# A gated recurrence: the gate's bias as a TensorE product, a gelu piece re-placed, and other filler products in the last block

## The edit

- The bias no longer goes through the activation. It is loaded as three rows (partitions 0, 32 and 64), split by DVE into three bfloat16 parts, scaled like the weights, and added by one product of `b_part` with ones for each half and block (512 columns). For half 1 this product opens the bank in step 1; for half 0 it follows in step 7.
- One part of the MLP's up product moves from step 1 to step 2.
- The second rounded gelu piece of half 1, which ran on ACT ahead of the state's tanh in step 0, is now made in step 15 of the block before, where the first already was: one piece ahead of the state's tanh, one behind it.
- Three DVE subtractions of block 1 are made ahead of the first step.
- The filler becomes three float32r products of 512 columns in place of four transposes of the identity. In block 14 it runs in steps 8, 9, 11 and 14 instead of 9 to 15.

```diff
...
         upT = sb("upT", [P, C, D])
         up_hi, up_lo = (sb(f"up_{w}", [P, C, D], F32R) for w in ("hi", "lo"))
         wz_hi, wz_lo = (sb(f"wz_{w}", [P, C, D], F32R) for w in ("hi", "lo"))
+        ones_bf = sb("ones_bf", [P, TOK], BF16)
+        b_rows, b_rest = (sb(f"b_{w}", [P, D]) for w in ("rows", "rest"))
+        b_hi, b_mid, b_part = (sb(f"b_{w}", [P, D], BF16) for w in ("hi", "mid", "part"))
         w1 = sb("w1", [P, C, D])
         ones_row = sb("ones_row", [1, P])
         w_max = sb("w_max", [P, 1])
...
         LAST = NBLK - 1
 
         QS = (2, 3, 1, 0)
+
+        FIRST_LO = ((0, 0), (0, 1), (1, 0))
 
         TAIL = ((0, SH), (SH, TB - 3), (TB - 3, TB))
 
...
                 pe.wait_ge(v_masked, 2 * n + groups[-1] + 1)
                 adapter(a1T, mlp[m], v_sb, m, groups, mlp_made)
 
+            def gate_bias(n, m, start):
+
+                if start:
+
+                    wait(pe, gate_out, 2 * TB * (n - 1))
+                pe.matmul(pre_gate[n % 2][m][:, :], b_part[:, m * P:(m + 1) * P], ones_bf[:, :],
+                          start=start, stop=False, skip_group_check=True)
+
             def gate_z_f32(m, k, half, stop=False):
 
                 pe.wait_ge(z_made, 2 * half + 2 - k)
...
             def gate_z(n, m, k, part):
 
                 made = z_lo_made if part == "hl" else z_hi_made
-                first = part == "hh" and k == 1
+
+                first = part == "hh" and k == 1 and m == 0
                 if first:
 
-                    wait(pe, gate_out, 2 * TB * (n - 1))
+                    pe.wait_ge(v_masked, 2 * (n + 1))
                 pe.wait_ge(made, 4 * (n - 1) + 2 * (2 - k))
                 parts_product(pre_gate[n % 2][m][:, :], wz_hi, wz_lo, z_hi[:, k, :], z_lo[:, k, :], m, k, part,
                               start=first)
 
             def keep_busy():
 
-                for _ in range(4):
-                    pe.transpose(mlp[1][:, 0:P], ident[:, :], ident[:, :])
+                for _ in range(3):
+                    product(mlp[1][:, :], up_hi, hid_hi[:, 0, :], 0, 0, start=True, stop=True)
 
             def side_work(s, n):
                 front, mid = n + 2 < NBLK, n + 1 < NBLK
...
                     up_base(n + 1, 1, 0, ("hh",))
                 if mid and s == 1:
                     up_base(n + 1, 1, 0, ("lh", "hl"))
-                    up_base(n + 1, 1, 1, ("hh", "lh"))
+                    up_base(n + 1, 1, 1, ("hh",))
+                    gate_bias(n + 1, 1, True)
                 if mid and s == 2:
-                    up_base(n + 1, 1, 1, ("hl",))
+                    up_base(n + 1, 1, 1, ("lh", "hl"))
                     up_base(n + 1, 0, 0, ("hh", "lh"))
                 if mid and s == 3:
                     up_adapter(n + 1, 1, (0,))
...
                     gate_z(n + 1, 1, 1, "hh")
                     gate_z(n + 1, 0, 1, "lh")
                     gate_z(n + 1, 1, 1, "lh")
+                    gate_bias(n + 1, 0, False)
                 if front and s == 8:
                     down_base(n + 2, 0, 0)
                 if front and s == 9:
...
                     m, k = (0, 1) if s == 0 else (1, 1) if s == 2 else (s - 6, 0)
                     pe.wait_ge(gate_out, 2 * s + m + 1)
                     gate_z_f32(m, k, 1)
-                if n == LAST or (not front and s > 8):
+                if n == LAST or (not front and s in (8, 9, 11, 14)):
                     keep_busy()
 
             def step(n, s):
...
                 mm = up_base_f32(m, 1)
             mm.then_inc(s_up0, 1)
             down_adapter(1, 1, banks=pre_gate[1])
+            pe.wait_ge(s_bias, 1)
+            for m in range(C):
+                gate_bias(0, m, True)
 
             pe.wait_ge(s_scaled, 2)
             for m in range(C):
                 for k in range(C):
                     pe.matmul(pre_gate[0][m][:, 0:B], wT[:, k, m * P:(m + 1) * P], condT[:, k, :],
-                              start=(k == 0), stop=False, skip_group_check=True)
+                              start=False, stop=False, skip_group_check=True)
             pe.wait_ge(s_rows, 2)
             for m in (1, 0):
                 up_adapter(0, m)
...
 
                     act.wait_ge(gate_ready[c], 2 * (TB * n + s + 1))
                     act.activation(gl[c][:, :, 0], pre_gate[n % 2][c][:, s * B:(s + 1) * B],
-                                   ACT.Tanh, bias=half_b[:, c:c + 1], scale=gate_scale).then_inc(gate_out, 1)
+                                   ACT.Tanh, scale=gate_scale).then_inc(gate_out, 1)
 
             def state_tanh(n, s):
 
...
 
             def early_side_work(s, n):
                 front, mid = n + 2 < NBLK, n + 1 < NBLK
-                if mid and n > 0 and s == 0:
-                    gelu_hi(n + 1, 1, 1)
                 if front and s == 14:
                     gelu_hi(n + 2, 0, 1)
+                if front and s == 15:
+                    gelu_hi(n + 2, 1, 0)
 
             def side_work(s, n):
                 front, mid = n + 2 < NBLK, n + 1 < NBLK
...
                 if front and s in (13, 14):
                     gelu(n + 2, 1, s - 13)
                 if front and s == 15:
-                    gelu_hi(n + 2, 1, 0)
-
+                    gelu_hi(n + 2, 1, 1)
+
+            act.wait_ge(s_zero, 1)
+            for i in range(3):
+                nc.scalar.dma_start(b_rows[32 * i:32 * i + 1, :],
+                                    b.rearrange("(a d) -> a d", a=1)).then_inc(s_b, 16)
             act.wait_ge(s_dve, VARIANCE)
             act.activation(stat[:, 3:4], stat[:, 2:3], ACT.Sqrt).then_inc(s_act, 1)
 
...
 
             def side_work(s, n):
                 front, mid = n + 2 < NBLK, n + 1 < NBLK
-                if mid and s in (0, 1):
+                if mid and s in (0, 1) and (n > 0 or (1, s) not in FIRST_LO):
                     hid_lo_piece(n + 1, 1, s)
                 if mid and s in (2, 3):
                     mask_piece(n + 1, v_made, v_masked, v_sb, pre_gate[(n + 1) % 2][0], s - 2)
...
                 ins.then_inc(s_dve, 1)
                 dve.wait_ge(s_dve, chain[0])
 
+            dve.memset(b_rows[:, :], 0.0).then_inc(s_zero, 1)
             dve.wait_ge(s_cond_in, 16)
             link(dve.tensor_reduce(stat[:, 0:1], cond_sb[:, :], AX.X, ALU.add))
             link(dve.tensor_scalar(stat[:, 1:2], stat[:, 0:1], 1.0 / D, None, ALU.mult))
...
             last.then_inc(s_cond, 1)
 
             link(dve.tensor_scalar(leak_col[:, :], cols[:, 3, :], -2.0, 2.0, ALU.mult, ALU.add))
-            link(dve.tensor_scalar(half_b[:, :], cols[:, 4, :], 0.5, None, ALU.mult))
+
+            link(dve.memset(ones_bf[:, :], 1.0))
+            link(dve.memset(b_part[:, :], 0.0))
+            dve.wait_ge(s_b, 16 * 3)
+            link(dve.tensor_copy(b_hi[:, :], b_rows[:, :]))
+            link(dve.tensor_tensor(b_rest[:, :], b_rows[:, :], b_hi[:, :], ALU.subtract))
+            link(dve.tensor_copy(b_mid[:, :], b_rest[:, :]))
+            link(dve.tensor_copy(b_part[0:1, :], b_hi[0:1, :]))
+            link(dve.tensor_copy(b_part[32:33, :], b_mid[32:33, :]))
+            link(dve.tensor_tensor(b_part[64:65, :], b_rest[64:65, :], b_mid[64:65, :], ALU.subtract))
 
             def add_bias2(i, bnk):
                 dve.wait_ge(s_wturn, i + 1)
...
             dve.wait_ge(s_scaled, 1)
             dve.tensor_scalar(wT[:, :, :].rearrange("p c n -> p (c n)"), wT[:, :, :].rearrange("p c n -> p (c n)"),
                               w_unit_col[:, 0:1], None, ALU.mult).then_inc(s_scaled, 1)
+            dve.tensor_scalar(b_part[:, :], b_part[:, :], w_unit_col[:, 0:1], None, ALU.mult).then_inc(s_bias, 1)
 
             dve.wait_ge(mid_made, 2)
             for g in range(G):
...
             for hi, lo, full in ((up_hi, up_lo, upT[:, :, :]), (wz_hi, wz_lo, wT[:, C:2 * C, :])):
                 link(dve.tensor_copy(hi[:, :, :], full))
                 dve.tensor_tensor(lo[:, :, :], full, hi[:, :, :].bitcast(F32), ALU.subtract).then_inc(s_parts, 1)
+
+            for m, half in FIRST_LO:
+                hid_lo_piece(1, m, half)
             for m in (1, 0):
                 z_piece(0, m, 0)
             for m in (1, 0):
...
             dve.wait_ge(z_made, 4)
             for c in range(C):
                 leak_h(c, condT[:, c, :], 0, 0)
-            for half in range(2):
-                hid_lo_piece(1, 0, half)
 
             for n in range(NBLK):
                 for s in range(TB):
...
```

More of the change, by code:

```diff
@@ L25, with build @@
 VARIANCE = 6
-def build(nc, x, cond, small, Wt, up, down_in, w1_in, W2, out):
+def build(nc, x, cond, small, Wt, up, down_in, w1_in, W2, b, out):
     B, D = cond.shape
@@ L94, in build @@
         stat = sb("stat", [B, 8])
[L95 to L98, removed]
+        small_sb = sb("small_sb", [P, 4 * C + C * B + 4 * C * R])
+        cols = small_sb[:, 0:4 * C].rearrange("p (i c) -> p i c", c=C)
+        condT = small_sb[:, 4 * C:4 * C + C * B].rearrange("p (c b) -> p c b", c=C)
```

(11 more changed lines are left out.)

## What the kernel has to compute

```python
# layer 0: an MLP with adapters of rank 8 generated from the conditioning
c = layernorm(cond) * gamma + beta
a1, b1, a2, b2 = split(gelu(c @ W1 + bias1) @ W2 + bias2)
mid = gelu(x @ down + (x @ a2) @ b2)
x = x + x + mid @ up.T + (mid @ b1) @ a1          # x + (x + out)

# layer 1: a gated recurrence over 256 time steps, started from cond
def step(h, z_t):
    gate = sigmoid(h @ Wh.T + z_t @ Wz.T + b)
    h_new = tanh(h * (1 - alpha) + gate * z_t)
    return h_new, h_new
x = x + scan(step, cond, x)
```

## Baseline

| | before |
|---|---|
| median of 3 runs | 446.34 us (444.94 to 446.88) |
| profiled execution | 444.28 us, span 442.6 us |
| PE matmul busy | 426.5 us (96%), 4808 instructions |
| DVE busy | 360.1 us (81%) |
| ACT busy | 298.1 us (67%) |
| chain that ended last | DVE 55%, ACT 22%, PE 14%, DMA 4%, issue 3% |
| idle of ACT before the gate tanh (L603) | 67.8 us, 46.2 of it ended by DVE L731 |
| idle of DVE before the scan (L740) | 49.8 us, all ended by ACT L603 |

### One profiled run, no edit

How to read it: one execution, slowest core, us unless ns; L and a number is a source line. 1 busy time by engine, 2 the same in 40 slices (tenths; PEclk the granted TensorE clock), 3 DMA queues, 4 the chain that set the end, 5 groups by cost and what they waited for, 6 DMA issues and landing times.

```text
span 442.6 us, 13551 instructions
## 1 busy us (share of the span) xinstructions
PE 426.5 (96%) x4808; PEld 301.3 (68%) x4808; DVE 360.1 (81%) x1824; ACT 298.1 (67%) x1736; POOL 27.9 (6%) x39
## 2 busy tenths in 40 slices
PE   6989999999999999999999999999999999998897
PEld 3447867676666767676766767676767767677685
DVE  3245888888888888888888888888888888887775
ACT  2033776767777777777777777767777777775644
POOL 2000000010101000010101010000101010000000
PEclk9999999999999999999999999999999999998955
DMA  7970236362524245362634244353635242240301
GB/s 269 423 292 9 88 96 97 97 97 97 83 55 108 47 106 87 97 97 97 97 86 75 57 105 67 97 96 97 97 97 91 61 97 44 63 84 1 48 1 50
DMA packets 11444, 42.66 MB, mean 96 GB/s; under 512 B 1488, under 2 KB 2160, under 8 KB 10352
## 3 DMA queue, kind: packets, MB, share of 16 engines
q0 software_dynamic: 4176, 15.21, 22.0%
q1 hardware_dynamic: 7200, 26.58, 17.5%
HBM read 18.19 MB, written 23.59 MB: 94 GB/s over the span
## 4 chain that ended last, share of the span: by engine, by line
DVE 55%; ACT 22%; PE 14%; DMA 4%; issue 3%; SPq 1%; DVEq 0%; ACTq 0%
DVE pre L740 24%; ACT pre L603 15%; DVE h_lo L749 9%; DVE pre L731 7%; ACT z_hi L589 5%; PE pre_gate L436 4%; DMA w<-in_W 4%; DVE z_lo L725 4%; DVE zp L703 4%; PE mlp L296 3%; DVE hid_lo L719 3%; PE mlp L364 2%; DVE u_sb L695 2%; DVE v_sb L695 2%; PE pre_gate L296 1%
## 5 line engine op out<-in xcount | busy, mean ns | idle before, releaser
L740 DVE TENSOR_TENSOR_SCAN pre<-zp,pre 128x64 f32<-128x64 f32 x512 | 121.4, 284 | 49.8 <-ACT pre L603 49.8
L603 ACT ACTIVATE pre<-pre_gate,half_b 128x32 f32<-128x32 f32 x512 | 112.5, 258 | 67.8 <-DVE pre L731 46.2
L436 PEld LDWEIGHTS pre_gate<-h_hi,wh_part 128*128 128x128 f16 x1530 | 73.9, 97 | 95.5 <-ACT h_hi L611 91.6
L436 PE MATMUL pre_gate<-h_hi,wh_part 128*128 128x32 f16 x1530 | 119.4, 179 | 3.8 <-ACT h_hi L611 3.4
L436 PE MATMUL pre_gate<-h_all,wT 128*128 128x32 f32 x510 | 106.5, 292 | 0.0
L731 DVE SCALAR_TENSOR_TENSOR pre<-h_all,leak_col,zp 128x32 f32<-128x32 f32 x510 | 105.9, 253 | 0.0
L749 DVE TENSOR_TENSOR h_lo<-h_all,h_hi 128x32 f16<-128x32 f32 x510 | 80.8, 185 | 2.7 <-ACT h_all L612 2.7
L436 PEld LDWEIGHTS pre_gate<-h_all,wT 128*128 128x128 f32 x510 | 78.3, 193 | 1.9
L611 ACT ACTIVATE h_hi<-pre 128x32 f16<-128x32 f32 x256 | 50.8, 198 | 42.3 <-DVE pre L740 42.3
L612 ACT ACTIVATE h_all<-pre 128x32 f32<-128x32 f32 x512 | 72.3, 195 | 0.0
L436 PE MATMUL pre_gate<-h_lo,wh_part 128*128 128x32 f16 x765 | 72.0, 178 | 0.0
(11 more groups left out here) (114 smaller groups left out, 469.1 us busy)
## 6 DMA issues: line engine op xcount, KB each, us to landing
xT<-in_x SPq DMA_DIRECT2D x16, 512.0 KB, 4.1
w<-in_W SPq DMA_DIRECT2D x8, 1024.0 KB, 15.7
out<-h_all POOLq DMA_DIRECT2D x15, 512.0 KB, 5.5
out<-z_hi SPq DMA_DIRECT2D x14, 512.0 KB, 4.9
out<-z_lo POOLq DMA_DIRECT2D x14, 512.0 KB, 5.3
wT<-in_Wt SPq DMA_DIRECT2D x1, 512.0 KB, 10.9
out<-yT SPq DMA_DIRECT2D x1, 512.0 KB, 2.7
down<-in_down SPq DMA_DIRECT2D x1, 256.0 KB, 2.8
```

Of the source, the lines that this page charges most:

```text
L436: return pe.matmul(pre_gate[n % 2][m][:, s * B:(s + 1) * B], weights[:, m * P:(m + 1) * P], h, start=False, stop=stop, skip_group_check=True)
L603: act.activation(gl[c][:, :, 0], pre_gate[n % 2][c][:, s * B:(s + 1) * B], ACT.Tanh, bias=half_b[:, c:c + 1], scale=gate_scale).then_inc(g ...
L740: dve.tensor_tensor_scan(pre[c].rearrange("p b j -> p (b j)"), zp[:, n % 2, c, s, :, :].rearrange("p b j -> p (b j)"), gl[c].rearrange("p ...
```

## Timing with the edit

Faster: a run takes 5.2% less time than it did.

| | before | after |
|---|---|---|
| median of 4 runs | 445.97 us (444.94 to 446.88) | 422.75 us (421.61 to 424.06) |
| ratio after/before | | 0.9481, 95% interval 0.9446 to 0.9516 |
| span of the profiled execution | 442.6 us | 419.9 us |
| gate tanh, mean of one | 258 ns | 182 ns |
| granted clock, mean of the run | 0.971 | 1.00 |

The granted clock is the share of TensorE's full clock that the chip lets through: 1.00 is its upper level (2.4 GHz), 0.50 its lower one (1.2 GHz). The changed kernel is 5.2% faster; 430 us was predicted with a range of 423 to 440, so the gain is larger than the range allowed. The page of the changed kernel: the granted clock, the chain that ended last, and the groups that answer to the earlier trace rows.

The account below looks back on a forecast made before the run. The prediction took 256 dependent steps to be bound by both gates' work on ACT and DVE, PE close behind, never bytes. Sum: 446.3 - 13 (bias) - 2.3 (clock) - 1 (gelu) = 430 us, range 423 to 440.

Parts of the forecast that it names:

- the gelu piece: Moving it away from step 0, ahead of the state tanh: perhaps 0.07 us in each of 14 blocks, 1 us saved.
- the column: Gate tanh's bias operand: dropping it saves about 63 ns per step, 16 us over 256 steps, counted as 13 us.
- the clock: PE at half speed in the last 23 us: real products probably hold full speed, counted as 2.3 us saved.
- PE's share: PE, 96% busy, gets further 512-column products in steps 1 or 2 and 7: 13 us counted instead of 16.
- twelve steps at half speed: Steps slowed near the kernel's end: 0.235 us each, 2.8 us in all.
- one slow step: In block 14: holds about 0.9 us more lost to PE's half speed.
- The start: Two bias products on PE cost about 0.4 us; the first scan, not queued behind subtractions, saves as much: zero.
- The rival in which the tanh keeps its length and the clock falls: 63 ns per step stay; three 512-column products at half speed stretch twelve last steps by 0.3 us: 450 us; slower 0.04.

## Looking back

### Why the prediction had the direction and the main cause, but too small a gain

The main cause of the 23.2 us (445.97 to 422.75 us) is the bias column of the gate tanh. With that operand alone taken away from the kernel before, the tanh fell from 258 to 182 ns and the kernel from 445.10 to 427.74 us, 17.4 us. The filler alone gave 3.5 us, the gelu piece alone 2.7 us. The three add up to 23.5 us, close to the whole change; that they do so is partly luck. With the short tanh in place the new filler is worth more (5.5 us in the last two blocks in place of 3.3 us), and the gelu piece less (step 0 falls from 1.60 to 1.50 us, not from 1.75 to 1.58 us), and the bias products take 1.1 us back.

The prediction put the time at 430 us, its range at 423 to 440 us. It had the column as the largest term, and rightly; the step that failed is the size of its terms. It priced the column at 63 ns a step where 76 ns were measured, the clock at 2.3 us where the filler alone gave 3.5 us, and the gelu piece at 1 us where it alone gave 2.7 us.

- **The column's price was taken as 63 ns; it is 76 ns.** The prediction compared the gate tanh, which writes to PSUM (258 ns), with the state tanh, which writes to SBUF without a column (195 ns). Without the column the gate tanh takes 182 ns, so it is 13 ns shorter than the state tanh for reasons other than the column, and the difference of 63 ns hid that. The two differ in where they write, in the layout of what they read and write, and in their scale (from a register, and a constant); which of these makes the 13 ns was not tested. A step is cut by as much as the tanh, 1.517 to 1.438 us where PE is not in the way (the first tanh of a pair, for which the scan waits, fell from 262 to 182 ns): 256 x 0.079 = 20 us of latency in place of the 16 us of the sum. This is the largest mis-sized term.
- The Trainium skill, page "ScalarE: Activation LUTs", section "What ACT_TABLE_LOAD costs", says that each per-partition pointer operand of an activation adds about 93 ns. The runs agree in kind and give 76 ns, and the measurement decides. The same page, section "Step-by-step: what each stage is for", calls PSUM the destination of lower latency for ScalarE; 182 ns into PSUM beside 195 ns into SBUF fit that, but no run here changed the destination alone.
- **PE's share was about right in size, and only in part for the reason given.** The prediction took 3 us off because PE was 96% busy, got products more and had little slack to follow a shorter step. The full 79 ns in 16 steps would be 1.26 us a block and the gelu piece another 0.15 us (24.54 to 24.39 us alone); blocks 1 to 13 gained 1.24 us each, so 0.17 us is lost in each, and block 0 gained 0.37 instead of about 1.3 us. That is some 3 us. Most of it is not the price of the bias products themselves: with them left out a block of the changed kernel fell only from 23.30 to 23.24 us and block 0 from 25.24 to 24.94 us, 1.1 us in all. The rest stands in steps that keep more than 1.44 us without the bias products too, as steps 0, 2, 6, 14 and 15 (1.50, 1.48, 1.47, 1.47 and 1.47 us): PE's other work no longer fits behind the shorter step there, which is the likely reading and was not tested by itself. The chain of waits fits it: DVE 55% and ACT 22% before, PE 83% after, and PE 88% with the column alone away and no product added.
- **The clock was worth more than the 2.3 us counted.** The prediction had 2.8 us for twelve steps at half speed (the trace of before has eleven) and 0.9 us for one slow step, and took a discount because the new filler might not hold the clock. It did hold it: the filler alone in the kernel before kept a granted clock of 1.00 (the 2.4 GHz level) through both last blocks and gave 3.5 us. Besides, the two terms help each other. In the kernel before the clock was at 0.50 (the 1.2 GHz level) for 3.4 us of block 14 and in the last 18.4 us of steps; with the short tanh and the old filler it was so for 10.2 us of block 14 and in the last 13.8 us of steps, and the two last blocks took 50.3 us against 44.8 us in the changed kernel, 5.5 us. Part of this may lie in where the filler stands, which no run separates: in that run the clock fell in step 8 of block 14, at 385.69 us, which had no filler in the old schedule, while the block's first transposes came at 386.44 us.
- **The reason given for the clock was wrong.** The prediction laid the fall to the transposes and expected real products to hold the clock; the runs do not show such a difference of kind. With six transposes for filler, spanning 0.85 us of a step of 1.44 us, the kernel ran 421.68 us at a mean clock of 0.998 or more in all four runs. With only two real products, 0.71 us, it lost the clock in three runs of four and took 425.09 us; with the short tanh and the four old transposes, 0.64 us, in all four. So the kind of instruction does not decide; the fillers that kept PE busy for longer in each step held the clock, those that did so for less lost it. What exactly the clock goes by stays open. The Trainium skill, page "TensorE: Matmul & The Clock Gate", section "Part 4: PE-mode transpose", says that the transpose mode doesn't count as busy time in the same way; in the run with six transposes no such difference shows, and the measurement decides.
- **The gelu piece was worth 2.7 us, not 1, and by another way.** The prediction had it delaying the state tanh on ACT in step 0, and colliding with its neighbour in step 15. The trace of before shows the state tanh on time, 0.63 us after the gate tanh. What came late was PE: a product that stands ahead of the gate products waited for the gelu piece until 241.48 us, and PE reached the gate products 0.37 us after the state was there, against 0.10 us in a step without this wait. With the piece moved alone, step 0 fell from 1.75 to 1.58 us in 14 blocks, 2.4 us, and step 15 stayed at 1.52 us, as ACT had a gap for one piece on each side of the state tanh.
- **The start cost nothing that the profiles show, as forecast:** the first gate tanh is at 43.13 us before and 43.16 us after, with two products more on PE. But two other kernels with the start of before had it at 42.68 and 44.10 us, so a cost and a saving of 0.4 us each can't be seen in one profile, and that they cancel is not shown. The rival in which the tanh keeps its length and the clock falls, 450 us, did not happen in either half. Its 1.25 us for three 512-column products at half speed was too low: with the column alone away, two such products at the lower clock spanned 1.20 us (from 388.11 us on).

In numbers, the way from 430 us: about 4 us for the column, 1.2 to 1.5 us for the clock, 1.7 us for the gelu piece, which give 423 us.

### What to carry to other kernels

In a chain of short dependent activations, a bias column that is the same in every step is a fixed latency paid each time; here a 512-column product per block and half, 1.1 us in all, replaced 76 ns in each of 256 steps. To price an operand from a profile, compare instructions that differ in nothing else, or the difference mixes effects, and give the price a range if there are none. The trace of before held two pairs: 258 and 195 ns, with different destinations, gave 63 ns; 284 and 195 ns, both from PSUM into SBUF but a gelu beside a tanh, would have given 89 ns; 76 ns lie between. And when a side piece seems to delay a chain, look at which engine stands waiting for it: the late one may be the consumer. Check too where a filler stands, not only how long it is: in one run the clock had already fallen in a step that had none, ahead of the first filler.

### What the runs showed of the hardware that was not expected

- Transposes of the identity kept TensorE's clock at its upper level as well as real products, once there were six in a step (0.85 us) and not four (0.64 us).
- With a filler between these (two products, 0.71 us) the same kernel kept the clock in one run and lost it for part of the time in three, with times from 422.06 to 428.51 us. The one run that was profiled had 1.00, and alone would have called the filler sufficient.
- A per-partition bias column costs a 128x32 tanh from PSUM into PSUM 76 ns (258 to 182 ns), a scale held in a register stayed and did not keep it from the 182 ns. A tanh of that size from PSUM into SBUF takes 195 ns.
